# Two attention passes share eight PSUM banks: two slots of two banks for the maxima, three single banks for the scores

**Profiler page.** How to read it: one execution, slowest core, us unless ns; L and a number is a source line. 1 busy time by engine, 2 the same in 40 slices (tenths; PEclk the granted TensorE clock), 3 DMA queues, 4 the chain that set the end, 5 groups by cost and what they waited for, 6 DMA issues and landing times. The chain is left out here.

```text
span 2180.4 us, 26455 instructions
## 1 busy us (share of the span) xinstructions
PE 1553.8 (71%) x8836; PEld 990.6 (45%) x8858; DVE 1203.9 (55%) x2212; ACT 851.3 (39%) x1054; POOL 459.0 (21%) x401
## 2 busy tenths in 40 slices
PE   7937886648885459992445269999440599999994
PEld 4612332313333338882113123232340599999993
DVE  4638885558881241113692266774222577777774
ACT  2204776117773211111111125556211455556661
POOL 0010000010102014431520100000205344445441
PEclk9967999859996679996776669999665799999997
DMA  7562330243320157764002432220023677766763
GB/s 238 212 178 45 60 74 20 95 82 71 68 36 17 67 173 176 184 156 121 29 19 87 140 58 55 49 58 3 27 102 116 193 202 200 200 193 180 195 179 87
DMA packets 201454, 242.34 MB, mean 111 GB/s; under 512 B 27408, under 2 KB 144016, under 8 KB 201360
## 3 DMA queue, kind: packets, MB, share of 16 engines
q1 hardware_dynamic: 184992, 220.43, 34.9%
q0 software_dynamic: 14304, 18.65, 5.5%
q10 hardware_dynamic: 2064, 2.10, 0.3%
HBM read 172.51 MB, written 68.21 MB: 110 GB/s over the span
## 5 line engine op out<-in xcount | busy, mean ns | idle before, releaser
L1864 PE MATMUL mx_ps<-mx_x_hi,mx_up_hi 128*128 128x256 f32 x736 | 206.8, 281 | 13.7 <-DVE mx_x_lo L1957 13.7
L822 DVE CUSTOM_DVE_ANT_0 x1a_masked<-x1a_ps,mask_q 128x512 f32<-128x512 f32 x256 | 166.5, 688 | 81.6 <-PE x1a_ps L711 80.5
L1864 PE MATMUL mx_ps<-mx_x_lo,mx_up_hi 128*128 128x256 f32 x736 | 207.2, 282 | 0.0
L1864 PE MATMUL mx_ps<-mx_x_hi,mx_up_lo 128*128 128x256 f32 x736 | 206.7, 281 | 0.0
L1953 DVE TENSOR_TENSOR mx_up_lo<-mx_staged,mx_up_hi 128x1024 fp32r<-128x1024 f32 x92 | 162.7, 1769 | 53.8 <-ACT mx_up_hi L1906 52.9
L825 DVE TENSOR_REDUCE x0a_shift<-x0a_ps 128x1 fp32r<-128x512 f32 x256 | 164.7, 685 | 35.4 <-PE x0a_ps L711 26.8
L825 DVE TENSOR_REDUCE l0a_shift<-l0a_ps 128x1 fp32r<-128x512 f32 x256 | 164.7, 685 | 35.1 <-PE l0a_ps L711 26.5
L795 ACT ACTIVATE x1a_probs<-x1a_ps 128x1024 f32<-128x1024 f32 x128 | 124.4, 1022 | 121.8 <-PE x1a_ps L727 121.8
L795 ACT ACTIVATE l0a_probs<-l0a_ps 128x1024 f32<-128x1024 f32 x128 | 123.9, 1022 | 98.4 <-PE l0a_ps L723 95.8
L795 ACT ACTIVATE x0a_probs<-x0a_ps 128x1024 f32<-128x1024 f32 x128 | 123.8, 1022 | 72.6 <-PE x0a_ps L723 70.0
L1822 POOL TENSOR_TENSOR mx_down_lo<-mx_staged,mx_down_hi 128x1024 fp32r<-128x1024 f32 x46 | 131.3, 2872 | 78.7 <-ACT mx_down_hi L1909 78.7
(11 more groups left out here) (345 smaller groups left out, 3145.1 us busy)
## 6 DMA issues: line engine op xcount, KB each, us to landing
mx_staged<-in_L_ffn_gate_up_w SPq DMA_DIRECT2D x184, 256.0 KB
mx_staged<-in_L_ffn_down_w SPq DMA_DIRECT2D x46, 512.0 KB, 5.8
ee_up<-in_L_ffn_w SPq DMA_DIRECT2D x32, 512.0 KB, 5.0
x_k<-pr_x_hi SPq DMA_DIRECT2D x32, 256.0 KB
ee_down<-in_L_ffn_w SPq DMA_DIRECT2D x16, 512.0 KB, 3.8
l0a_q<-q_parts SPq DMA_DIRECT2D x32, 192.0 KB, 4.7
l0a_k<-l_k SPq DMA_DIRECT2D x32, 192.0 KB, 5.2
x0a_q<-q_parts SPq DMA_DIRECT2D x32, 192.0 KB, 4.8
```

The costliest lines, as they stand in the source:

```text
L822: nc.vector.tensor_tensor_reduce(masked[:, j], ps[:, bank], masks[0][:, sc], 1.0, LEAST, ALU.add, ALU.max, largest[:, m:m + 1]).then_inc(m ...
L1864: last = nc.tensor.matmul(ps[:, 2 * (pair % 2) + which, f * SLOTS:(f + 1) * SLOTS], w[:, par, pair, k, which, cols], x[:, par, k], start=( ...
```

**Old kernel.**

| | before |
|---|---|
| median of 3 runs | 2186.01 us |
| the profiled execution | 2182.16 us, span 2180.4 us |
| busy PE / DVE / ACT / POOL | 1553.8 / 1203.9 / 851.3 / 459.0 us |
| l0a, 175 to 365 us: PE / DVE / ACT busy, granted clock | 162.75 / 151.50 / 139.50 us, 0.95 |
| x0a, 475 to 666 us: PE / DVE / ACT busy, granted clock | 164.14 / 151.24 / 139.47 us, 0.94 |
| x1a, 1305 to 1500 us: PE / DVE / ACT busy, granted clock | 188.13 / 136.80 / 111.49 us, 1.00 |

**Computes.**

```python
q = split(query @ Wq.T + bq)
k = split(key @ Wk.T + bk)
v = split(value @ Wv.T + bv)
scores = jnp.einsum('bhqd,bhkd->bhqk', q, k) / HD ** 0.5
...
scores = jnp.where(mask == 0, jnp.asarray(-jnp.inf, scores.dtype), scores)   # x1a only
attn = jax.nn.softmax(scores, axis=-1)
ctx = jnp.einsum('bhqk,bhkd->bhqd', attn, v)
```

**Modification.** The ring becomes two slots of two adjacent banks. A pair of maxima takes one slot; without a mask one `tensor_reduce` over both banks takes the place of two. A set of transposes takes a whole slot too. The second pass keeps three banks in place of four, head by head in turn, and each exponential covers one head (128x512) in place of two (128x1024). TensorE still issues the scores in pairs, and its wait before a pair is for the head that last used the second bank of the pair.

```diff
-    RING, RING_BANKS, OUT_BANK = 4, 3, 7
+    SCORE_BANKS, RING, RING_SLOTS, OUT_BANK = 3, 3, 2, 7
...
         def take(use, semaphore, count):
-            bank_of[use] = RING + len(over) % RING_BANKS
+            bank_of[use] = RING + len(over) % RING_SLOTS * 2
             over.append((semaphore, count))
         def take_pair(k):
-            for j in range(2):
-                take(("max", k, j), max_done, 2 * k + j + 1)
+            take(("max", k), max_done, (2 if masks else 1) * (k + 1))
...
+        head_at = lambda n, pair, j: (2 * n + pair) * 2 + j
...
             def free_bank(use):
-                if place[use] >= RING_BANKS:
-                    pe.wait_ge(*over[place[use] - RING_BANKS])
+                if place[use] >= RING_SLOTS:
+                    pe.wait_ge(*over[place[use] - RING_SLOTS])
                 return bank_of[use]
...
-                banks = [free_bank(("max", k, j)) for j in range(2)]
-                for j, bank in enumerate(banks):
+                bank = free_bank(("max", k))
+                for j in range(2):
...
-                    last = nc.tensor.matmul(ps[:, bank], q4[half, ...
+                    last = nc.tensor.matmul(ps[:, bank + j], q4[half, ...
...
-                if n:
-                    pe.wait_ge(exp_done, 2 * (n - 1) + pair + 1)
+                if head_at(n, pair, 1) >= SCORE_BANKS:
+                    pe.wait_ge(exp_done, head_at(n, pair, 1) - SCORE_BANKS + 1)
...
-                    last = nc.tensor.matmul(ps[:, 2 * pair + j], k4[half, ...
+                    last = nc.tensor.matmul(ps[:, head_at(n, pair, j) % SCORE_BANKS], k4[half, ...
...
-                pe.wait_ge(exp_done, 2 * n + 2)
+                pe.wait_ge(exp_done, head_at(n, 1, 1) + 1)
...
-                        nc.scalar.activation(probs[:, tc, 2 * pair:2 * pair + 2], ps[:, 2 * pair:2 * pair + 2],
-                                             ACT.Exp, scale=HD ** -0.5).then_inc(exp_done, 1)
+                        for j in range(2):
+                            nc.scalar.activation(probs[:, tc, 2 * pair + j], ps[:, head_at(n, pair, j) % SCORE_BANKS],
+                                                 ACT.Exp, scale=HD ** -0.5).then_inc(exp_done, 1)
...
-                for j in range(2):
-                    bank, m = bank_of["max", k, j], column(pair, sc, j)
-                    if masks:
+                bank, first = bank_of["max", k], column(pair, sc, 0)
+                if not masks:
+                    nc.vector.tensor_reduce(shift[:, i % 2, first:first + 2 * SC + 1:2 * SC], ps[:, bank:bank + 2], axis=AX.X,
+                                            op=ALU.max, negate=True).then_inc(max_done, 1)
+                else:
+                    for j in range(2):
...
-                        nc.vector.tensor_tensor_reduce(masked[:, j], ps[:, bank], masks[0][:, sc], 1.0, LEAST,
+                        nc.vector.tensor_tensor_reduce(masked[:, j], ps[:, bank + j], masks[0][:, sc], 1.0, LEAST,
                                                        ALU.add, ALU.max, largest[:, m:m + 1]).then_inc(max_done, 1)
-                    else:
-                        nc.vector.tensor_reduce(shift[:, i % 2, m:m + 1], ps[:, bank], axis=AX.X, op=ALU.max, negate=True)\
-                          .then_inc(max_done, 1)
```

More of the change, by code:

```diff
@@ L707, in max_scores @@
                     pe.wait_ge(heads_loaded[i % NG], i // NG * 64 + 64)
-                banks = [free_bank(("max", k, j)) for j in range(2)]
-                for j, bank in enumerate(banks):
+                bank = free_bank(("max", k))
+                for j in range(2):
                     half = slice(j * HALF, j * HALF + ROWS_H)
-                    last = nc.tensor.matmul(ps[:, bank], q4[half, 2 * (i % NG) + pair, sc * P:(sc + 1) * P],
+                    last = nc.tensor.matmul(ps[:, bank + j], q4[half, 2 * (i % NG) + pair, sc * P:(sc + 1) * P],
                                             k4[half, 2 * (i % NG) + pair], start=True, stop=True)
@@ L718, in scores @@
                     pe.wait_ge(aug_loaded, AUG_DMAS * 16 * (i + 1))
-                if n:
-                    pe.wait_ge(exp_done, 2 * (n - 1) + pair + 1)
+                if head_at(n, pair, 1) >= SCORE_BANKS:
+                    pe.wait_ge(exp_done, head_at(n, pair, 1) - SCORE_BANKS + 1)
                 for j in range(2):
                     half = slice(j * HALF, j * HALF + ROWS_H + 1)
-                    last = nc.tensor.matmul(ps[:, 2 * pair + j], k4[half, 2 * g + pair, tc * P:(tc + 1) * P],
+                    last = nc.tensor.matmul(ps[:, head_at(n, pair, j) % SCORE_BANKS], k4[half, 2 * g + pair, tc * P:(tc + 1) * P],
                                             q4[half, 2 * g + pair], start=True, stop=masks is None)
@@ L726, in scores @@
                     for j in range(2):
-                        last = nc.tensor.matmul(ps[:, 2 * pair + j], masks[2][:], masks[1][:, tc],
+                        last = nc.tensor.matmul(ps[:, head_at(n, pair, j) % SCORE_BANKS], masks[2][:], masks[1][:, tc],
                                                 start=False, stop=True)
@@ L815, in maxima @@
                 dve.wait_ge(max_scores_ready, k + 1)
-                for j in range(2):
-                    bank, m = bank_of["max", k, j], column(pair, sc, j)
-                    if masks:
+                bank, first = bank_of["max", k], column(pair, sc, 0)
[4 more added lines that the diff above has]
+                    for j in range(2):
+                        m = column(pair, sc, j)
                         if k:
@@ L821, in maxima @@
                             dve.sem_inc(max_seen, 1)
-                        nc.vector.tensor_tensor_reduce(masked[:, j], ps[:, bank], masks[0][:, sc], 1.0, LEAST,
+                        nc.vector.tensor_tensor_reduce(masked[:, j], ps[:, bank + j], masks[0][:, sc], 1.0, LEAST,
                                                        ALU.add, ALU.max, largest[:, m:m + 1]).then_inc(max_done, 1)
-                    else:
-                        nc.vector.tensor_reduce(shift[:, i % 2, m:m + 1], ps[:, bank], axis=AX.X, op=ALU.max, negate=True)\
-                          .then_inc(max_done, 1)
                 if k % (2 * SC) == 2 * SC - 1:
-                    dve.wait_ge(max_done, 2 * (k + 1))
+                    dve.wait_ge(max_done, (2 if masks else 1) * (k + 1))
                     if masks:
```

**Predicted.** It took l0a and x0a as bound by VectorE and x1a by TensorE. 2186 us plus 20 for l0a and x0a and 50 for x1a gave 2256 us; it predicted 2254 us, range 2222 to 2284.

**Outcome.** The kernel now needs 3.6% more time.

The changed kernel takes 2265.48 us (median of 4 runs, 2255.23 to 2269.24), against 2185.74 us before it (4 runs). The ratio is 1.0359, with a 95% interval of 1.0326 to 1.0393: slower by about 80 us. The forecast was 2254 us with a range of 2222 to 2284.

The account below looks back on a forecast made before the run.

Parts of the forecast that it names:

- The limits: l0a and x0a go at VectorE's pace (TensorE idles 24.5 us in 64 chunks); x1a is TensorE-bound, busy 188 of 195 us.
- The wait: Second score pair waits for its chunk's first exponential: 1.1 us later than now in x0a, 0.97 us later in x1a.
- The release: In x0a, the step after the exponential before the second score pair may start, estimated at 0.2 us.
- The masked attention: x1a: nearly nothing absorbs the later second pair; 0.85 us by 64 chunks is 54 us, less 4: plus 50 us.
- The gain while the maxima run ahead: x1a, 14 pairs of maxima ahead: some 4 us gained, from the gaps alone.
- The unmasked attentions: l0a and x0a: perhaps 0.8 us absorbed; 0.25 us by 64 chunks is 16 us, less 6: plus 10 us each.
- The gain of the 14 pairs of maxima that run ahead: l0a and x0a: one reduction over both banks and matmuls hidden behind it save about 6 us in each.
- The sum: Whole kernel: 2186 + 20 (l0a and x0a) + 50 (x1a) = 2256 us.
- The way out that was named for the other side: Stall hidden in TensorE's waits in l0a and x0a, much absorbed in x1a: 2156 us; faster by over 0.2% had chance 0.07.

Follow-up runs that it names:

- the kernel with the wait alone: Kernel before, with one exponential per head, four score banks, the old ring and the wait three banks need: 2291.07 us against 2177.94, ratio 1.0527.

**Why the prediction was right, and which of its terms were off.**

The main cause: with three score banks in place of four, TensorE may issue a chunk's second pair of scores only once the chunk's own first exponential is done, and as TensorE works in a fixed order, it stands idle for about 0.75 us in each of 64 chunks of all three attentions (a chunk is 128 keys of four heads). With one exponential per head and that wait, but with four score banks and the old ring, the kernel took 2291.07 us against 2177.94 us, a ratio of 1.0527. The same kernel without the wait took 2179.95 us against 2178.86 us, a ratio of 1.0011. With three score banks and the old ring the ratio was 1.0486. The ring of two slots and the joint reduction then give back a part, which leaves the 1.0359 of the change.

With three banks the second pair writes a bank that the first exponential reads, so the wait can't be dropped in this order, only filled. The Trainium skill, on its page "PSUM — Partial Sum Buffer", section "PSUM bank collisions raise a hardware error", gives the rule to guard PSUM by semaphores for each bank and quadrant of 32 partitions, or more simply for each bank. No run here leaves the guard out. The wait was filled: with the weighing of the chunk before (its product with the values, 1.06 us of TensorE) issued between the two pairs of scores, the changed kernel came to a ratio of 1.0073.

Point by point:

- The limits. The forecast called the unmasked attentions bound by VectorE and the masked one by TensorE. This held before the change. After it, TensorE's order with its wait binds all three, and VectorE idles in each chunk (0.20 and 0.50 us in one of x0a).
- The wait. It was forecast that the second pair starts 1.3 us after the first in x0a, and 0.97 us later than before in x1a. In x0a it started 1.16 us after (592.68 to 593.84), and in x1a 0.78 us later (1.68 us after the first in place of 0.90). The time from scores to exponential (0.50 us) and the exponential (0.60 us) were right. The release, from the end of the exponential to the matmul that waits for it, was estimated at 0.2 us and took about 0.05 us: in x1a the exponential ends at 1464.55 + 0.60 = 1465.15 and the matmul starts at 1465.20.
- The masked attention, forecast at +50 us, grew by 37.3 us. 54 us for its chunks were too many: a chunk grew by 0.67 us and not by 0.85, and the 64 chunks with their end by 45.7 us. With three score banks and the old ring a chunk grew by 0.81 us (3.75 to 4.56), which is the 0.97 us less the 0.15 us by which the release was oversized, with nothing absorbed. The remaining difference is the ring: with two slots the next maximum pair starts 0.99 us after the weighing, with three single banks it started 1.14 us after. The gain while the maxima run ahead was 8.4 us, not 4; the gaps between its reductions before were 0.46 to 0.55 us, and the 0.38 us used for it were read from x0a.
- The unmasked attentions, forecast at +10 us each, grew by 28.2 us (l0a) and 21.3 us (x0a). This is the term that was mis-sized most. TensorE's idle time and matmul tails were credited with absorbing 0.8 of 1.1 us, and 0.25 us a chunk were carried on, where 1.1 less 0.8 is 0.3 (19 us in place of 16). Measured, the second pair starts 0.92 us later than before (1.16 us after the first in place of 0.24), 0.58 us of it is absorbed, and 0.34 us are left (2.81 to 3.15), some 22 us a stage. The rest is TensorE's clock, which the sum had left out. The first 8 chunks of each ran in half clock (granted clock 0.50, rising within the eighth), 7 of them at 4.7 to 5.0 us, where before 4 did, at up to 4.3 us. That is about 7 us a stage in this profile, and l0a's last three chunks ran at 4.1 us in place of 2.7. Both belong to the profiled run, and the last section shows that the wait does not by itself lengthen the half clock.
- The gain of the 14 pairs of maxima that run ahead, forecast at 6 us for each unmasked attention, was 7 us: a pair went from 1.67 to 1.14 us.
- The sum, +20 us for the two unmasked attentions and +50 us for the masked one, came out as +49.5 and +37.3 us. The two errors are of opposite sign, and the forecast of 2254 us lies 11 us below the 2265.48 measured. That it lies so near is partly luck. The sum itself gives 2256 us, and no reason stands for the 2 us less.

The way out that was named for the other side (the stall hidden in TensorE's waits, 2156 us) did not come: the new idle time of 0.76 us a chunk was longer than the 0.38 us (24.5 us in 64 chunks of x0a) that TensorE had idled for VectorE.

**What to carry to other kernels.**

When a buffer is taken from a producer that works in a fixed order, write down for each write which read it now waits for, and whether that read belongs to the same round. If it does, the producer stands idle for the consumer's step and the handshake, less what it does meanwhile, here 0.75 us a chunk. What that costs depends on what set the pace: the unmasked chunk, in which TensorE had waited for VectorE anyway, grew by 0.34 us, the masked one, where it had hardly idled, by 0.67 us, or 0.81 us with the old ring. Then look in the order for work that depends on neither and put it there; here 1 us of weighing took four fifths of the loss away. But the place of such work may matter for another ring too. The same move on the old banks cost 7.9%, by estimate more than half of it because the weighing had kept two uses of that ring apart, and with the two slots it brought a new wait of 1.00 us in the masked chunks with transposes.

**What the runs showed of the hardware that was not expected.**

- Splitting an activation is cheaper than mean durations say. Two 128x1024 exponentials took 1.94 us and four 128x512 took 2.07 us back to back, 0.13 us more, while the mean durations (1022 and 595 ns) would give 2.04 and 2.38 us: the records of neighbours on ScalarE overlap.
- How long TensorE stays at half clock after a pause differs much between kernels that do nearly the same. The stretches of the changed kernel (PE, PEld, DVE, ACT and POOL busy us with counts, granted clock, share of DMA, GB/s) before and after the rise in l0a:

```profile
169.00:205.00 36.00, 30.63 (x116) 9.07 (x116) 18.83 (x18) 17.59 (x33) 0.53 (x2) 0.50 0.14 31
210.00:300.00 90.00, 69.67 (x468) 23.70 (x472) 68.14 (x63) 67.01 (x123) 5.47 (x16) 1.00 0.31 60
```

At 0.50, which is 1.2 GHz, TensorE was busy 30.63 of 36 us and the clock did not rise; at 1.00, 2.4 GHz, it was busy 69.67 of 90 us and the clock stayed. In the kernel before the half clock ended in l0a 16 us after the first exponential, here after 37 us, and in the kernel with the wait alone, whose plain unmasked chunks at full clock take the same 3.15 us, after 9 us (2 chunks).

It differs within one profile too. With three score banks and the old ring l0a and x0a run matmuls of the same shapes and number, but the first 7 chunks of l0a were in half clock and only 3 of x0a. The first row is of l0a before its rise, the second of x0a from 17 us after its first exponential on:

```profile
175.00:206.00 31.00, 25.12 (x96) 7.75 (x100) 17.01 (x29) 15.38 (x29) 0.53 (x2) 0.50 0.13 26
526.00:560.00 34.00, 26.11 (x176) 8.33 (x176) 28.27 (x47) 25.38 (x47) 1.21 (x3) 1.00 0.36 63
```

So the added wait does not by itself make the rise late: in l0a and x0a the kernels with it had 2, 3, 7 and 8 such chunks, the kernel before 4. What decides it stays open, and the 7 us a stage put down to it above hold for this profile only.

The Trainium skill says on its page "TensorE: Matmul & The Clock Gate", section "What's actually happening", that the clock follows how busy the engine has been and that the same kernel can spend a different number of matmuls cold from run to run. The busy share alone does not tell the stretches above apart (0.85 at half clock, 0.77 at full clock in l0a of the changed kernel), so these rows don't bear out the first. The second fits the spread here, though no kernel was profiled twice; over the four runs of the changed kernel the mean granted clock went from 0.847 to 0.853 and the time from 2269.24 to 2255.23 us.
